# A decoder kernel in which DMA transfers transpose the probabilities of every second unit of the self-attention

## The chip, the cores and the metric

The kernel runs on one core of one Trainium2 chip. The engines of that core are TensorE (PE in the profile; PEld is its weight load), VectorE (DVE), ScalarE (ACT), GpSimd (POOL) and SyncE (SP), which here does nothing but issue DMA transfers. Each has its own queue of instructions, worked off in order, and they meet through semaphores. The metric is the device time of one execution in microseconds (us); the median of three runs counts.

## The reference, cut to what matters

The whole is a six-layer decoder on x (2 batches, 256 rows, width 512) and a context (2 batches, 512 rows, width 512). The change touches only the fourth part, a causal self-attention with 32 heads of width 16:

```python
qkv = hidden_states @ w_attn + b_attn
q, k, v = jnp.split(qkv, 3, axis=-1)
scores = jnp.einsum('bqhd,bkhd->bhqk', q, k) * SCALE
scores = jnp.where(causal[None, None], scores + bias[None], -jnp.inf)
attn = jax.nn.softmax(scores, axis=-1)
out = jnp.einsum('bhqk,bkhd->bqhd', attn, v).reshape(B, S, HIDDEN)
return out @ w_proj + b_proj
```

The product of `attn` with `v` contracts over the keys. TensorE contracts over partitions, and the probabilities come with the queries on the partitions, so each block of them must be transposed first.

## The kernel before

**Stages.** The stages follow each other: the first three layers (to about 108 us of the trace), the self-attention loop (to about 297 us), its output projection, the cross-attention over 8 groups of heads, and the last layer. Only the self-attention loop is changed.

**The loop.** It has 8 rounds (`i` = 0 to 7), the first and the last written out and the six between them in a hardware loop, two rounds a pass. A round has 8 steps, and a step handles one unit (`u` = 0 to 7): one head and one batch, with all 256 queries. Even units belong to batch 0, odd ones to batch 1. Because of the causal mask a unit has 384 columns: 128 queries against 128 keys, and the other 128 queries against 256 keys. Beside its units each round projects 128 rows of the context to the keys and values of the later cross-attention, as three products for each term (L1680 to L1682, called context products below).

**The way of one unit**, with the engines and lines of the profile:
- PE computes its scores (`scores`, L1874 and L1875) into bank 1 (even unit) or 2 (odd unit).
- DVE adds the bias and takes the row maxima (`maxima`, L1372) into `rowp`, and ACT takes the exponentials in place (`exponentials`, L822).
- DVE writes the probabilities as the sum of two fp16 parts into `phl` (`two_parts`, L1334 the high part, L1336 the remainder). There is one such buffer of 2 x 384 columns for even units and one for odd ones.
- PE transposes the six 128x128 blocks of both parts (`transpose_probs`, L1841) into bank 3 (even) or 4 (odd).
- DVE (even units, L1341) or ACT (odd units, L804) copies the transposed parts to `ptb` (`transposed_out`).
- PE multiplies them with `v3` (`probs_values`, L1859); written PV(u) below.

**The order.** It is written by hand. In step u, PE does: the transposes of unit u-2, the scores of unit u, context products, PV(u-2), and in some steps the transposing of stacked queries and keys (L1831) or of the context's keys (L1902). In step u, DVE does: the two parts of unit u-1, the copy of unit u-2 (where u is even), the maxima of unit u, and the sums for the context's keys: L1379 in steps 2 and 4, L1390 in steps 3 and 5. The L1390 of step 3 writes the rows that PE's context products of step 4 wait for (semaphore `k_row`). DVE also reduces the finished outputs (`rows_sum`, L1346) in steps 2 and 6, once PE has done PV(7) and PV(3).

**The semaphores of the change.** `phl_ready` counts units whose two parts stand, `pt_psum` units that PE has transposed, `pt_even` and `pt_odd` units copied to `ptb`, `pv_done` units that are multiplied. `two_parts` waits until the unit two before it has been transposed, because it overwrites its buffer.

**The SP queue.** In each round it waits for the context products of the round before (`kv_done`) and then loads the next 256 KB of context (`ctr`, L401). After the loop come `wpraw` (1 MB), `stg` (1 MB) and the mask.

Of the kernel before, what the change touches and what calls it, by code (L numbers as in the profile page):

```python
# [15 lines left out]
P = 128  # L16
B, S, S2, D = 2, 256, 512, 512
# [24 lines left out]
def decoder_kernel(nc, x, ctx, ctxT, amask, w0T, m0T, qs, wfT, fbias, centT, asg,  # L42
                   waT, ba, wpT, bp, wqT, wkT, wvT, woT, nw, wbT, bb, raT, br, lb, const, out):
    with ExitStack() as st:
# [24 lines left out]
        def sem(name):  # L69
            return st.enter_context(nc.semaphore(name))  # L70
# [230 lines left out]
        pt_psum = sem("pt_psum")  # L301
        pt_even = sem("pt_even")
        pt_odd = sem("pt_odd")
# [64 lines left out]
        def _(sp):  # L368
# [28 lines left out]
            sp.dma_start(bpb[:], bp.partition_broadcast(P)).then_inc(d_bp, 16)  # L397
            with sp.Fori(1, CT // 2) as j:
                for n in range(2):
                    sp.wait_ge(kv_done, j * 8 - 4 + 4 * n)  # L400
                    sp.dma_start(ctr[n], ctile[:, :, bass.ds(j * 2 * P + n * P, P)]).then_inc(d_ctl[n], 16)  # L401
            sp.wait_ge(stacked, 2 * PAIRS)
            sp.dma_start(wpraw[:], wpT.rearrange("(c p) n -> p c n", p=P)).then_inc(d_wp, 16)
            sp.wait_ge(kv_done, 4 * CT - 2)

            wq_g = wqT.rearrange("(c p) n -> p c n", p=P)
            wo_g = woT.rearrange("(h p) n -> p h n", p=P)
            sp.dma_start(stg[:], wq_g[:, :, 0:D]).then_inc(d_stg, 16)
            sp.wait_ge(kv_done, 4 * CT)
# [253 lines left out]
        def _(act):  # L663
# [137 lines left out]
            def transposed_out(i, u):  # L801

                act.wait_ge(pt_psum, i * 8 + u + 1)
                act.activation(ptb[:, 1, :], bank16f[4][:, 0:2 * KQ], ACT.Copy).then_inc(pt_odd, 1)  # L804
# [244 lines left out]
        def _(dve):  # L1049
# [278 lines left out]
            def two_parts(i, u):  # L1328

                dve.wait_ge(ex_done, i * 16 + 2 * u + 2)  # L1330
                if not (isinstance(i, int) and i * 8 + u < 2):
                    dve.wait_ge(pt_psum, i * 8 + (u - 1))
                r = rowp[:, u % 2, :]
                dve.tensor_scalar(phl[:, u % 2, 0, :], r, PSCALE, None, ALU.mult).then_inc(ph_high, 1)  # L1334
                dve.wait_ge(ph_high, i * 8 + u + 1)
                dve.scalar_tensor_tensor(phl[:, u % 2, 1, :], r, PSCALE, phl[:, u % 2, 0, :], ALU.mult,  # L1336
                                         ALU.subtract).then_inc(phl_ready, 1)

            def transposed_out(i, u):
                dve.wait_ge(pt_psum, i * 8 + u + 1)  # L1340
                dve.tensor_copy(ptb[:, 0, :], bank16f[3][:, 0:2 * KQ]).then_inc(pt_even, 1)  # L1341

# [20 lines left out]
            def dve_body(i, first=False):  # L1363
# [31 lines left out]
                for u in range(8):  # L1395
                    if u == 6:
                        rows_sum(i, 0)
                    if u == 2 and not first:
                        rows_sum(i - 1, 1)
                    if u:  # L1400
                        two_parts(i, u - 1)
                    elif not first:
                        two_parts(i - 1, 7)
                    if u % 2 == 0 and u:
                        transposed_out(i, u - 2)
                    elif u == 0 and not first:
                        transposed_out(i - 1, 6)
                    maxima(u)
                    if u in (2, 4):
                        key_sum(u // 2 - 1)  # L1410
                    if u == 6:
                        rows_out(i, 0)
                    if u == 2 and not first:
                        rows_out(i - 1, 1)
                    if u in (3, 5):
                        key_rows(u // 2 - 1)
# [6 lines left out]
            two_parts(CT - 1, 7)  # L1423
            transposed_out(CT - 1, 6)
            rows_sum(CT - 1, 1)
# [245 lines left out]
        def _(pe):  # L1671
# [161 lines left out]

            def transpose_probs(i, u):

                pe.wait_ge(phl_ready, i * 8 + u + 1)
                if not (isinstance(i, int) and i * 8 + u < 2):
                    pe.wait_ge(pt_odd if u % 2 else pt_even, i * 4 + u // 2)
                for part in range(2):
                    for k in range(3):  # L1840
                        ins = pe.transpose(bank16f[3 + u % 2][:, (3 * part + k) * P:(3 * part + k + 1) * P],  # L1841
                                           phl[:, u % 2, part, k * P:(k + 1) * P], idh[:])
                ins.then_inc(pt_psum, 1)

            def probs_values(i, u):
                e, hd, b = u // 4, u // 2 % 2, u % 2
                pe.wait_ge(pt_odd if u % 2 else pt_even, i * 4 + (u // 2 + 1))
                if u % 4 == 0:
# [16 lines left out]
            def pe_body(i, odd, first=False, last=False):  # L1865
# [45 lines left out]
                for u in range(8):  # L1911
                    if u >= 2:
                        transpose_probs(i, u - 2)
                    elif not first:
                        transpose_probs(i - 1, u + 6)
                    scores(u)
# [18 lines left out]
                if last:  # L1935
                    transpose_probs(i, 6)
                    transpose_probs(i, 7)
                    context_half(3, (0, 1))
# [290 lines left out]
```

## Time and profile before

| | |
|---|---|
| runs | 794.13 us median (793.11 to 795.36), 3 runs |
| profiled execution, own time | 793.37 us |
| its span, first to last instruction | 791.5 us, so 1.87 us lie around it |
| PE busy | 737.4 us, 93% of the span |
| DVE busy | 628.9 us, 79% |
| ACT busy | 483.3 us, 61% |
| POOL busy | 332.8 us, 42% |
| mean granted TensorE clock | 0.977 |

The busy shares are of the whole span. The change touches a loop that fills less than a quarter of it, so it must be read from the timeline of one round. In a timeline each row has a start in us from the start of the span, a duration, engine, line, operation and tiles, and in brackets how long the engine stood idle before it and what released it. Matmuls overlap, so the time that one costs is the distance between the starts of it and the next. The granted clock 1.00 is the upper level of TensorE's clock (2.4 GHz), 0.50 the lower (1.2 GHz).

### The profile page before, as it was taken

Reading aid. Unit: us, or ns where it says so; the run is one execution under the profiler, and the core shown is the slowest. Engines: PE = TensorE matmul, PEld = TensorE weight load, DVE = VectorE, ACT = ScalarE, POOL = GpSimd, SP = SyncE. Lnnn points to the kernel's source line nnn. Section 1 sums busy time; section 2 is a strip of 40 time slices with the busy share of each in tenths; the row PEclk is TensorE's granted clock in tenths of the full one; section 3 lists DMA queues with packets and bytes.
Section 4 is the critical chain, followed back from the end, with each engine's and each line's share of the span. In section 5 each row is a group of like instructions: output and inputs, shape, how many; then the busy total and the mean of one; then the engine's idle time right before and its main releaser. Section 6 shows DMA issues by size and latency. Waiting matters only on the chain.

```text
span 791.5 us, 14869 instructions
## 1 busy us (share of the span) xinstructions
PE 737.4 (93%) x4574; PEld 604.4 (76%) x4575; DVE 628.9 (79%) x1643; ACT 483.3 (61%) x1091; POOL 332.8 (42%) x322
## 2 busy tenths in 40 slices
PE   5698989999999978899999999999999999999895
PEld 3255867777777757688888888888888888888784
DVE  4869768888888875788978879779789788798876
ACT  2842447787878863566666576666666675756610
POOL 0255975554545445253432344145234332512323
PEclk9989998999999979999999999999999999999998
DMA  8730200000000112011110110111011101030101
GB/s 317 257 107 21 112 2 14 15 2 13 13 13 13 54 54 80 1 54 55 54 52 3 53 53 0 53 53 53 0 53 53 53 0 53 0 106 1 42 1 54
DMA packets 21844, 39.36 MB, mean 50 GB/s; under 512 B 1776, under 2 KB 6384, under 8 KB 21808
## 3 DMA queue, kind: packets, MB, share of 16 engines
q1 hardware_dynamic: 21808, 38.91, 14.7%
q8 instruction: 19, 0.31, 0.2%
q14 instruction: 17, 0.14, 0.1%
HBM read 37.86 MB, written 1.05 MB: 49 GB/s over the span
## 4 chain that ended last, share of the span: by engine, by line
PE 68%; DVE 14%; ACT 8%; issue 7%; DMA 1%; POOL 1%; DVEq 0%; SPq 0%; POOLq 0%; ACTq 0%
PE bank L1680 17%; PE bank L1682 17%; PE bank L1681 17%; PE bank L2033 7%; ACT rowp L822 2%; DVE ptl L1505 2%; PE bank L1703 2%; PE bank L1841 1%; DVE rowp L1372 1%; PE bank L1831 1%; DVE px L1490 1%; ACT wqh L810 1%; PE bank L1859 1%; PE bank L2001 1%; DVE ptb L1341 1%
## 5 line engine op out<-in xcount | busy, mean ns | idle before, releaser
L948 ACT ACTIVATE px<-px,small 128x512 f32<-128x512 f32 x128 | 91.5, 716 | 121.3 <-DVE small L1490 121.3
L591 POOL TENSOR_TENSOR wol<-stg,woh 128x512 fp32r<-128x512 f32 x32 | 40.5, 1299 | 113.3 <-ACT woh L908 113.3
L1505 DVE TENSOR_TENSOR ptl<-bank,pth 128x512 fp32r<-128x512 f32 x128 | 82.2, 682 | 5.9 <-ACT pth L954 4.7
L606 POOL TENSOR_TENSOR small<-small,half 128x4 f32<-128x4 f32 x32 | 36.1, 1128 | 116.2 <-DVE small L1468 116.2
L1490 DVE CUSTOM_DVE_ANT_0 px<-bank,mk 128x512 f32<-128x512 f32 x128 | 82.7, 681 | 1.6 <-PE bank L1682 1.6
L1680 PE MATMUL bank<-ptl,vh 128*128 128x256 f32 x256 | 75.1, 293 | 5.6 <-DVE ptl L1505 3.7
L822 ACT ACTIVATE rowp<-rowp,nrm 128x128 f32<-128x128 f32 (+1 forms) x128 | 57.1, 448 | 36.4 <-DVE nrm L1372 35.5
L1682 PE MATMUL bank<-pth,vh 128*128 128x256 f32 x256 | 72.6, 284 | 0.0
L1681 PE MATMUL bank<-pth,vl 128*128 128x256 f32 x256 | 72.6, 284 | 0.0
L2033 PE MATMUL bank<-cst,px 128*128 128x128 f32 x512 | 70.2, 278 | 1.3 <-DVE px L1499 1.1
L954 ACT ACTIVATE pth<-bank 128x512 fp32r<-128x512 f32 x128 | 69.6, 597 | 1.6 <-PE bank L2033 0.7
L1499 DVE TENSOR_SCALAR px<-px,small 128x512 f32<-128x512 f32 x128 | 62.3, 487 | 4.5
L2033 PEld LDWEIGHTS bank<-cst,px 128*128 128x128 f32 x512 | 57.6, 142 | 5.8 <-DVE px L1499 3.3
L1510 DVE TENSOR_TENSOR otl<-bank,oth 128x256 fp32r<-128x256 f32 x64 | 26.9, 421 | 38.2 <-ACT oth L959 37.8
L1680 PE MATMUL bank<-kl,qth 128*128 128x512 f32 x128 | 55.8, 436 | 0.6 <-DVE qtl L1480 0.5
L1680 PEld LDWEIGHTS bank<-ptl,vh 128*128 128x128 f32 x256 | 48.9, 191 | 8.6 <-issue 7.4
L1680 PE MATMUL bank<-wql,xth 128*128 128x512 f32 x128 | 51.1, 399 | 0.7 <-ACT yb L926 0.7
L1680 PE MATMUL bank<-wol,oth 128*128 128x512 f32 x128 | 50.4, 394 | 1.0 <-issue 1.0
L1681 PE MATMUL bank<-wqh,xtl 128*128 128x512 f32 x128 | 50.5, 395 | 0.0
L1682 PE MATMUL bank<-kh,qth 128*128 128x512 f32 x128 | 50.5, 394 | 0.0
L1682 PE MATMUL bank<-wqh,xth 128*128 128x512 f32 x128 | 50.4, 394 | 0.0
L1682 PE MATMUL bank<-woh,oth 128*128 128x512 f32 x128 | 50.0, 391 | 0.0
(254 smaller groups left out, 2197.6 us busy)
## 6 DMA issues: line engine op xcount, KB each, us to landing
stg<-in_wqT SPq DMA_DIRECT2D x8, 1024.0 KB, 5.6
stg<-in_woT SPq DMA_DIRECT2D x8, 1024.0 KB, 5.2
waraw<-in_waT SPq DMA_DIRECT2D x1, 3072.0 KB, 15.2
ctxn<-in_ctx SPq DMA_DIRECT2D x2, 1024.0 KB, 12.7
ctr<-in_ctxT SPq DMA_DIRECT2D x8, 256.0 KB, 2.8
wkraw<-in_wkT SPq DMA_DIRECT2D x1, 2048.0 KB, 7.8
wvraw<-in_wvT SPq DMA_DIRECT2D x1, 2048.0 KB, 7.8
m<-in_m0T SPq DMA_DIRECT2D x2, 512.0 KB, 3.9
```

The source lines that it names most:

```text
L591: pool.tensor_tensor(wol[:, j, :], stg[:, j, :], woh[:, j, :].bitcast(F32), ALU.subtract)\
L606: pool.tensor_tensor(qpw[:, 4 * slot:4 * slot + 4], qss[:, 4 * slot:4 * slot + 4], half[:, 0:4], ALU.pow)\
L822: act.activation(r, r, ACT.Exp, scale=-1.0, bias=nrm[:, 2 * (u % 2) + q:2 * (u % 2) + q + 1], accum_out=zsum[:, z:z + 1]).then_inc(ex_done, 1)
L948: act.activation(px[k][:], px[k][:], ACT.Exp, scale=-1.0, bias=xmx[:, k:k + 1], accum_out=xz[:, k:k + 1]).then_inc(s_exp, 1)
L954: act.activation(pth[:, :, q * P:(q + 1) * P], bank[2 + q][:].rearrange("p (k q) -> p k q", q=P), ACT.Copy).then_inc(p_high, 1)
L1490: dve.tensor_tensor_reduce(px[k][:], of[:], mk[:, q, :], -1.0, 3e38, ALU.add, ALU.min, xmx[:, k:k + 1]).then_inc(s_max, 1)
L1499: dve.tensor_scalar(px[k][:], px[k][:], xzi[:, k:k + 1], None, ALU.mult).then_inc(p_norm, 1)
L1505: dve.tensor_tensor(ptl[:, :, cols], bank[2 + q][:].rearrange("p (k q) -> p k q", q=P), pth[:, :, cols].bitcast(F32), ALU.subtract).then_i ...
L1680: pe.matmul(into, lh, rl, start=first, stop=False)
L1681: pe.matmul(into, ll, rh, start=False, stop=False)
L1682: return pe.matmul(into, lh, rh, start=False, stop=last)
L2033: ins = pe.transpose(bank[2 + q][:, n * P:(n + 1) * P], px[k][:, n * P:(n + 1) * P], ident)
```

## The change

In the self-attention loop the even units no longer go through PE, bank 3 and DVE. A new helper `transpose_even` on SP waits for `phl_ready` of the unit, then for `pv_done` of the even unit before it (whose product reads the same half of `ptb`), and issues one transposing DMA transfer from `phl` to `ptb`: 128 partitions by 768 fp16 columns, 192 KB, as six blocks of 128 columns. It raises `d_pt` by 16 when it has landed. PE waits for `d_pt` ahead of PV of an even unit, and DVE waits for it ahead of `two_parts` of the next even unit. Odd units are handled as before; their counts on `pt_psum` are halved.

SP's loop gets one body per round (`sp_round`): the load of `ctr` comes ahead of the first transfer of a round. In the last round `wpraw` is loaded ahead of the transfer of unit 0 and `stg` ahead of that of unit 6.

The diff, cut to its core:

```diff
+            def transpose_even(i, u):
+                sp.wait_ge(phl_ready, i * 8 + u + 1)
+                if not (isinstance(i, int) and i * 8 + u < 2):
+                    sp.sem_inc(sp_passed, 1)
+                    sp.wait_ge(pv_done, i * 8 + (u - 1))
+                    sp.sem_inc(sp_passed, 1)
+                sp.dma_start_transpose(ptb[:, 0, :].rearrange("p (a q) -> p a q", q=P),
+                                       phl[:, 0].rearrange("p a k -> p (a k)")).then_inc(d_pt, 16)
+
+            def sp_round(i, odd, first=False, last=False):
+                for u in range(0, 8, 2):
+                    if u == 0 and not first and not last:
+                        sp.wait_ge(kv_done, i * 4)
+                        sp.dma_start(ctr[1 - odd], ctile[:, :, bass.ds(i * P + P, P)]).then_inc(d_ctl[1 - odd], 16)
+                    if u == 0 and last:
+                        sp.wait_ge(stacked, 2 * PAIRS)
+                        sp.dma_start(wpraw[:], wpT.rearrange("(c p) n -> p c n", p=P)).then_inc(d_wp, 16)
+                    if u == 6 and last:
+                        sp.wait_ge(kv_done, 4 * CT - 2)
+                        sp.dma_start(stg[:], wq_g[:, :, 0:D]).then_inc(d_stg, 16)
+                    transpose_even(i, u)
...
             def transposed_out(i, u):
 
-                act.wait_ge(pt_psum, i * 8 + u + 1)
+                act.wait_ge(pt_psum, i * 4 + u // 2 + 1)
...
                 if not (isinstance(i, int) and i * 8 + u < 2):
-                    dve.wait_ge(pt_psum, i * 8 + (u - 1))
+                    if u % 2:
+                        dve.wait_ge(pt_psum, i * 4 + u // 2)
+                    else:
+                        dve.wait_ge(d_pt, 16 * (i * 4 + u // 2))
...
-            def transposed_out(i, u):
-                dve.wait_ge(pt_psum, i * 8 + u + 1)
-                dve.tensor_copy(ptb[:, 0, :], bank16f[3][:, 0:2 * KQ]).then_inc(pt_even, 1)
...
             def probs_values(i, u):
                 e, hd, b = u // 4, u // 2 % 2, u % 2
-                pe.wait_ge(pt_odd if u % 2 else pt_even, i * 4 + (u // 2 + 1))
+                if u % 2:
+                    pe.wait_ge(pt_odd, i * 4 + (u // 2 + 1))
+                else:
+                    pe.wait_ge(d_pt, 16 * (i * 4 + (u // 2 + 1)))
...
                 for u in range(8):
-                    if u >= 2:
-                        transpose_probs(i, u - 2)
-                    elif not first:
-                        transpose_probs(i - 1, u + 6)
+                    if u % 2 and u > 1:
+                        transpose_odd(i, u - 2)
+                    elif u == 1 and not first:
+                        transpose_odd(i - 1, 7)
                     scores(u)
```

On PE, in step 4 of a round of the loop, before (L1841 is the transposing of unit 2, L1859 PV(2)):

```order
L1841 MATMUL bank<-idh,phl 128x128 [waits pt_even,phl_ready]
L1841 MATMUL bank<-idh,phl 128x128 x5
...
L1874 MATMUL bank<-kza,qt_110 128x128 [waits mx_done]
L1875 MATMUL bank<-kza,qt_110 128x256
L1680 MATMUL bank<-wvl,cth_103 128x512 [waits k_row]
...
L1859 ISA [waits pt_even]
L1859 MATMUL bank<-v_93,ptb 128x48 x4
...
L1902 MATMUL bank<-cst,yb 128x128 [waits b0_free,k_row]
```

and now (L1891 and L1892 are the scores, L1694 the first context product, L1876 PV(2), L1919 the keys):

```order
L1891 MATMUL bank<-kza,qt_110 128x128 [waits mx_done]
L1892 MATMUL bank<-kza,qt_110 128x256
L1694 MATMUL bank<-wvl,cth_103 128x512 [waits k_row]
...
L1876 ISA [waits d_pt]
L1876 MATMUL bank<-v_93,ptb 128x48 x4
...
L1919 MATMUL bank<-cst,yb 128x128 [waits b0_free,k_row]
```

The step begins with the scores, the six transposes are gone, and PV(2) waits for the transfer.

On DVE, in steps 4 and 5, before (L1334 and L1336 are the two parts of units 3 and then 4, L1341 the copy of unit 2):

```order
L1334 TENSOR_SCALAR phl<-rowp 128x384 [waits pt_psum,ex_done]
L1336 SCALAR_TENSOR_TENSOR phl<-rowp,phl 128x384 [waits ph_high]
L1341 COPY ptb<-bank 128x768 [waits pt_psum]
...
L1372 ISA rowp,nrm<-bank,bias 128x128 [waits bias_ready]
...
L1379 TENSOR_REDUCE nrm<-yb 128x4 [waits k_square]
L1382 TENSOR_SCALAR nrm<-nrm 128x4 [waits k_add]
...
L1334 TENSOR_SCALAR phl<-rowp 128x384 [waits pt_psum,ex_done]
```

and now:

```order
L1357 TENSOR_SCALAR phl<-rowp 128x384 [waits pt_psum,ex_done]
L1359 SCALAR_TENSOR_TENSOR phl<-rowp,phl 128x384 [waits ph_high]
...
L1391 ISA rowp,nrm<-bank,bias 128x128 [waits bias_ready]
...
L1398 TENSOR_REDUCE nrm<-yb 128x4 [waits k_square]
L1401 TENSOR_SCALAR nrm<-nrm 128x4 [waits k_add]
...
L1355 REGISTER_ALU [waits ex_done]
L1357 TENSOR_SCALAR phl<-rowp 128x384 [waits d_pt]
```

The copy is gone, and the high part of the even unit 4 waits for the transfer of unit 2.

On SP, in a round of the loop, now (before there were only the two rows with the `ctr` load):

```order
L415 ISA [waits kv_done]
L415 DMA ctr_100<-in_ctxT 128x4x128
L403 ISA
L406 REGISTER_ALU [waits phl_ready]
L408 DMA_TRANSPOSE ptb<-phl 128x6x128 [waits pv_done]
L403 REGISTER_ALU
L408 DMA_TRANSPOSE ptb<-phl 128x6x128 [waits phl_ready,pv_done]
```

The last two rows come three times. One queue now carries the loads and the transfers, in this order.

## Rows read from the trace of the kernel before

**Rows 1.** Timeline of PE in a steady round (start, duration, engine, line, work).

```profile
start us, us, engine line op out<-in xcount [idle before <-releaser]
...
200.97 0.50 PE L1841 MATMUL bank<-idh,phl 128*128 128x128 f16 x6
201.27 0.31 PE L1874 MATMUL bank<-kza,qt 128*128 128x128 f32 x1
...
203.07 0.35 PE L1859 MATMUL bank<-v,ptb 128*128 x6
...
208.54 0.32 PE L1859 MATMUL bank<-v,ptb 128*128 x6
...
211.49 0.51 PE L1841 MATMUL bank<-idh,phl 128*128 128x128 f16 x6 [0.46 <-DVE phl L1336]
...
212.64 0.50 PE L1680 MATMUL bank<-wvl,cth 128*128 128x512 f32 x1 [0.36 <-DVE yb L1390]
...
213.91 0.40 PE L1682 MATMUL bank<-wvh,cth 128*128 128x512 f32 x1
214.41 0.34 PE L1859 MATMUL bank<-v,ptb 128*128 x6
...
219.83 0.32 PE L1859 MATMUL bank<-v,ptb 128*128 x6
```

**Rows 2.** Timeline of DVE in the same round.

```profile
202.38 0.54 DVE L1341 COPY ptb<-bank 128x768 f16<-128x768 f16 x1
202.85 0.28 DVE L1372 CUSTOM_DVE_ANT_0 rowp<-bank,bias 128x128 f32<-128x128 f32 x1
...
204.76 0.56 DVE L1336 SCALAR_TENSOR_TENSOR phl<-rowp,phl 128x384 f16<-128x384 f32 x1
...
206.25 0.56 DVE L1346 TENSOR_REDUCE orow<-bank 128x128 f32<-128x384 f32 x1 [0.39 <-PE bank L1859]
...
210.71 0.72 DVE L1336 SCALAR_TENSOR_TENSOR phl<-rowp,phl 128x384 f16<-128x384 f32 x1
...
211.91 0.68 DVE L1390 TENSOR_TENSOR yb<-bank,nrm 128x512 f32<-128x512 f32 x1
...
216.02 0.56 DVE L1336 SCALAR_TENSOR_TENSOR phl<-rowp,phl 128x384 f16<-128x384 f32 x1
...
221.22 0.63 DVE L1336 SCALAR_TENSOR_TENSOR phl<-rowp,phl 128x384 f16<-128x384 f32 x1
```

**Rows 3.** Timeline of PE, the scores of unit 0 in round 1.

```profile
132.60 0.31 PE L1874 MATMUL bank<-kza,qt 128*128 128x128 f32 x1
```

**Rows 4.** Timeline of PE: scores of unit 0, PV(2) and PV(4) in the last round.

```profile
269.35 0.31 PE L1874 MATMUL bank<-kza,qt 128*128 128x128 f32 x1
...
281.68 0.32 PE L1859 MATMUL bank<-v,ptb 128*128 128x48 bf16 x6 [0.62 <-DVE ptb L1341]
...
287.88 0.42 PE L1859 MATMUL bank<-v,ptb 128*128 128x48 bf16 x6 [2.10 <-DVE ptb L1341]
```

**Rows 5.** Timeline of DVE in the last round, the second part of unit 2.

```profile
280.60 0.56 DVE L1336 SCALAR_TENSOR_TENSOR phl<-rowp,phl 128x384 f16<-128x384 f32 x1
```

**Rows 6.** Busy time by stretch, with the granted clock (column PEclk).

```profile
core 0: us, PE busy (x) PEld busy (x) DVE busy (x) ACT busy (x) POOL busy (x), PEclk, DMA share, GB/s
202.50:225.00 22.50, 21.38 (x184) 16.82 (x183) 18.94 (x66) 17.83 (x49) 11.67 (x15) 1.00 0.04 11
...
288.00:290.00 2.00, 2.00 (x16) 1.90 (x15) 1.82 (x10) 1.94 (x6) 0.36 (x1) 0.50 0.00 0
```

**Rows 7.** The page's part 6: transfers, KB each, median us from issue to landing.

```profile
ctr<-in_ctxT SPq DMA_DIRECT2D x8, 256.0 KB, 2.8
...
out<-xr SPq DMA_DIRECT2D x4, 256.0 KB, 2.0
```

**Rows 8.** The tile ctr: SP's time for one issue (min, median, max in ns).

```profile
L401 SPq DMA_DIRECT2D ctr<-in_ctxT x6: 373/373/396, 131.7 to 245.6; - x6
```

**Rows 9.** The tile ptb: DVE's copies of the even units (ns).

```profile
L1341 DVE COPY ptb<-bank x32: 543/548/551, 116.8 to 292.2; 128x768 f16<-128x768 f16 x32
```

More of the change, by code:

```diff
@@ L301, in decoder_kernel @@
         pt_psum = sem("pt_psum")
-        pt_even = sem("pt_even")
+        d_pt = sem("d_pt")
+        sp_passed = sem("sp_passed")
         pt_odd = sem("pt_odd")
@@ L397, in _ @@
             sp.dma_start(bpb[:], bp.partition_broadcast(P)).then_inc(d_bp, 16)
[L398 to L404, printed above, removed]
             wq_g = wqT.rearrange("(c p) n -> p c n", p=P)
             wo_g = woT.rearrange("(h p) n -> p h n", p=P)
-            sp.dma_start(stg[:], wq_g[:, :, 0:D]).then_inc(d_stg, 16)
+            def transpose_even(i, u):
[18 more added lines that the diff above has]
+                    transpose_even(i, u)
+            sp_round(0, 0, first=True)
+            with sp.Fori(0, CT // 2 - 1) as j:
+                sp_round(j * 2 + 1, 1)
+                sp_round(j * 2 + 2, 0)
+            sp_round(CT - 1, 1, last=True)
             sp.wait_ge(kv_done, 4 * CT)
@@ L1403, in dve_body @@
                         two_parts(i - 1, 7)
[L1404 to L1407, printed above, removed]
                     maxima(u)
@@ L1423, in _ @@
             two_parts(CT - 1, 7)
-            transposed_out(CT - 1, 6)
             rows_sum(CT - 1, 1)
@@ L1832, in transpose_stack, with transpose_odd @@
                 ins.then_inc(b0_full, 1)
-            def transpose_probs(i, u):
+            def transpose_odd(i, u):
                 pe.wait_ge(phl_ready, i * 8 + u + 1)
                 if not (isinstance(i, int) and i * 8 + u < 2):
-                    pe.wait_ge(pt_odd if u % 2 else pt_even, i * 4 + u // 2)
+                    pe.wait_ge(pt_odd, i * 4 + u // 2)
                 for part in range(2):
                     for k in range(3):
-                        ins = pe.transpose(bank16f[3 + u % 2][:, (3 * part + k) * P:(3 * part + k + 1) * P],
-                                           phl[:, u % 2, part, k * P:(k + 1) * P], idh[:])
+                        ins = pe.transpose(bank16f[4][:, (3 * part + k) * P:(3 * part + k + 1) * P],
+                                           phl[:, 1, part, k * P:(k + 1) * P], idh[:])
                 ins.then_inc(pt_psum, 1)
@@ L1935, in pe_body @@
                 if last:
-                    transpose_probs(i, 6)
-                    transpose_probs(i, 7)
+                    transpose_odd(i, 7)
                     context_half(3, (0, 1))
```

## The prediction

> **What bounds the kernel now.** I read first the busy time by stretch. In a steady round PE is busy 21.38 of 22.50 us and DVE 18.94, at the full clock [rows 6]: PE leads, but not alone. The scores of unit 0 start at 132.60 in round 1 and at 269.35 in round 7 [rows 3, 4], so a round takes 136.75 / 6 = 22.8 us.
>
> The timelines of PE and DVE show how the two hand the lead over. PE runs without a gap from step 0 to PV(7); there DVE's sum of rows has waited 0.39 us for it, at 206.25 [rows 2]. From there DVE leads: it works through to L1390 at 211.91, and PE has stood 0.46 us for the parts of unit 2 (211.49) and 0.36 us for L1390 (212.64) [rows 1, 2]. Then PE leads again. Its context products start 1.27 us / 5 = 0.25 us apart (212.64 to 213.91), so it was through with them at 214.16, but PV(2) starts at 214.41: 0.25 us for the copy of unit 2 on DVE [rows 1]. After that PE works almost without a gap to step 7.
>
> **What is removed.** Per round, four sets of transposes on PE and four copies on DVE. A set costs PE 201.27 - 200.97 = 0.30 us [rows 1]. A copy is busy for 0.548 us, 32 of them [rows 9], but the next instruction starts after 202.85 - 202.38 = 0.47 us [rows 2], and this is what it costs. Along the path above lie: the set of unit 6 in step 0, 0.30; the copy of unit 0 in DVE's stretch, 0.47; the wait at PV(2), 0.25; the set of unit 4 in step 6, 0.30. That is 1.3 us a round. The set of unit 0 and the set of unit 2 lie ahead of a wait of PE for DVE and give nothing of their own; the copies of units 2, 4 and 6 lie where DVE is not the last (after them ACT and PE are). If the transfers cost nothing, a round takes 22.8 - 1.3 = 21.5 us. ACT's work is unchanged.
>
> **What is added: the latency of a transfer.** Call L the time from the end of the second part of an even unit to the moment at which PE may start its PV: the signal to SP, SP's two waits and two semaphore increments, the issue, the transfer, its completion. How much of it is covered is read from the end of L1336 to the start of PV, 8 steps of one round:
> - unit 0: 204.76 + 0.56 = 205.32 to 208.54, 3.2 us
> - unit 2: 210.71 + 0.72 = 211.43 to 214.41, 3.0 us
> - unit 4: 216.02 + 0.56 = 216.58 to 219.83, 3.25 us
> - unit 6: 221.22 + 0.63 = 221.85 to the next round's 203.07 + 22.8 = 225.87, 4.0 us [rows 1, 2]
>
> In the changed kernel unit 2 loses the 0.25 us that PE waited, so 2.7 us are covered, and any excess goes straight onto the path, because PE leads from there. Unit 0 has a cushion: PE stands for DVE after it anyway (0.46 + 0.36 and the 0.30 of the removed set), so about 4.3 us are covered. For unit 4 the transfer must also wait for PV(2); a late PV(2) moves PV(4) with it, and I take 4.3 us. Unit 6: 4.0 us. So
>
> round = 21.5 + (L - 2.7) + (L - 4.0) + 2 x (L - 4.3), each bracket only where positive.
>
> A second chain gives nearly the same: DVE may overwrite `phl` of even units only after the transfer, so four times a round L and the two parts (0.4 + 0.56, with the signal 1.1) follow each other: a round is at least 4 x (L + 1.1). Who waits behind DVE's new wait: the maxima of the next unit, so ACT, so PE. The break-even of the loop is at L = 4.0.
>
> **How large is L?** No row shows a transposing transfer, so I bound it. From below: 256 KB took 2.0 us to HBM and 2.8 us from it [rows 7]; 192 KB as plain copies would be near these, with a quarter of a microsecond for SP's waits, L = 2.3 to 3.1. From above: if the six blocks go one after the other, each at the cost of a whole small transfer, 6 x 2.0 = 12 us. Between them: one issue keeps SP for 0.373 us [rows 8]. If a transposing transfer has to be issued block by block, with all blocks in flight together, the last one is issued five issues later: 5 x 0.373 = 1.9, plus 2.8, plus 0.5 for signal, waits and increments = 5.2 us. I take this value. The plain rows move whole rows of 512 bytes or more to the partition that they are read for; here every fp16 element changes partition, and a price at the lower end would mean that this is free. If the blocks go one after the other but pay the completion once, I count half a small transfer for each further one: 2.8 + 5 x 1.0 + 0.5 = 8.3 us, the third rival below. My range for L is 2.5 to 8.3.
>
> Neither end is excluded by a row, and a gain is not either.
>
> The Trainium skill speaks on both sides. Its page "VectorE: DVE Perf Modes" (The three transpose paths) gives 1309 ns for one 128x128 bf16 block by DMA and 390 ns on TensorE. By it six blocks in a row would be 7.9 us, and the sum would come out near the third rival's; the trace has 0.30 us for six blocks together on TensorE, less than the page's 390 ns for one, and no block by DMA.
>
> **The clock.** At L = 5.2 PE would stand about 2.5 us ahead of PV(2). In the last round a wait of 2.10 us, ending at 287.88 [rows 4], was followed by work at the lower level, 0.50 in the stretch after it [rows 6]. So I expect a spell at 1.2 GHz in each round. If it covers half of the 5.4 us between PV(2) and PV(4) (214.41 to 219.83 [rows 1]), that work costs some 3 us more, and the later waits of the round are shorter by 1 us: 2 us net.
>
> **First and last round.** In the last round step 4 has half the context products, and the cover is thinner: unit 2 stands at 280.60 + 0.56 = 281.16 and PV(2) started at 281.68 [rows 4, 5], 0.5 us later. L = 5.2 makes it 4.7 us late, but the 2.10 us that PE waited for the copy of unit 4 [rows 4] go: +3 us. The first round has few context products too; I count the same, so +6 us for both. The load of `wpraw` ahead of unit 0 there is covered by its 4.3 us. The `ctr` load of 2.8 us stands ahead of unit 0 in SP's queue but is issued with step 0 and has landed before unit 0's parts stand.
>
> **The sum.** At L = 5.2 a round is 21.5 + 2.5 + 1.2 + 0.9 + 0.9 = 27.0 by the first chain and 25.2 by the second. The brackets of the first overlap in part (an earlier wait makes the later ones shorter), so I take 26.4, and 28.4 with the clock. Six rounds: 6 x (28.4 - 22.8) = 33.6. With 6 for the ends: 39.6 us. The profiled execution's own time is 793.37, so 833. The median of the runs is 0.8 us above it, which changes nothing here.
>
> **Rivals.**
> 1. The transfer is as fast as a plain one (faster). Place: the wait ahead of PV(2); it decides at L = 4.0 and at about 3.9 with the ends. For it: the rows for 256 KB are 2.0 and 2.8 us, and DMA is idle (share 0.04 [rows 6]). At L up to 2.7 a round gives back 1.3: 793.4 - 7.8 = 785.6, and 784 if the first round gains too. At L = 3.3: 6 x 0.7 = 4.2, the ends cost 1: 790. Against it: everything that a transposition adds to a copy has to fit into 1 us. The page "Advanced Engine Details and Errata" of the Trainium skill (X-Bar Transpose (TRN2)) says that transposing DMAs are as fast as regular ones. By that rule this rival would win, and no row here shows it. Chance 0.30.
> 2. It meets the break-even, L = 3.8 to 4.1: within 0.3%. Chance 0.08.
> 3. The blocks are worked one after the other, L = 8.3 (slower still). Then the second chain rules: 4 x (8.3 + 1.1) = 37.6 us a round, PE and DVE mostly idle, 6 x 14.8 = 89, ends 10: 892. For it: one queue, one issuer, six blocks. Against it: 16 DMA engines that share nothing else at that time. Chance 0.15.
> 4. The change doesn't do what it says because SP comes late: it is held by `kv_done` or `stacked` ahead of unit 0. Against it: `kv_done` of the round before is complete in its step 7, two steps before unit 0's parts. If it cost 1 us once a round, the time would be 6 us more, inside the range.
>
> **How the numbers follow.** The forecast, L from 4.2 to 7, has 0.47 and its own range, 797 to 865. With the third rival that makes slower by over 0.3% (about what a measurement of this kernel can tell from no change) 0.62, faster 0.30, same 0.08. The range for 8 in 10 reaches from the first rival, at 784, to the third, at 892; beyond it lie L over 8 and a loss of clock in all rounds.
>
> **What would show it.** In the profile after: the time from issue to landing of the `ptb` transfers, which is the disputed number; SP's own time for one of them (0.4 us would speak for the first rival, 2 us or more for block by block); PE idle ahead of PV(2) with the DMA as releaser, 2 to 3 us; DVE idle ahead of the high part of even units; PEclk under 1.00 within the loop; scores of unit 0 some 28 us apart instead of 22.8. If landing takes under 3.5 us, the forecast falls, and the gain must appear as 0.3 us fewer on PE in step 0 and 6 and 0.47 us fewer on DVE ahead of L1390. If L is as estimated and the round is still under 25 us, my path through PV(2) is wrong.

## The result and the profile after

| | |
|---|---|
| before | 794.1 us median (792.37 to 795.36), 8 runs |
| after | 787.64 us median (785.60 to 790.45), 8 runs |
| ratio | 0.9927, 95% interval 0.9913 to 0.9942 |
| profiled execution after | 787.23 us, its span 785.1 us, so 2.13 us around it |
| forecast | 833, range 784 to 892; the first rival had 784 to 790 |

The kernel became faster by 6.5 us. The forecast did not come true; its first rival did: the transfer lands about as fast as a plain one. The same kernel was measured twice more, with ratios of 0.9956 and 0.9945 (below), so the gain is 3 to 6.5 us. That is under 1%, but in each of the three comparisons the interval lies below 1.

First the page of the kernel after: the span, part 1, and the row of part 6 on the transfers.

```profile
span 785.1 us, 14499 instructions
...
PE 723.4 (92%) x4383; PEld 589.7 (75%) x4383; DVE 617.4 (79%) x1611; ACT 483.7 (62%) x1091; POOL 332.0 (42%) x322
...
ptb<-phl SPq DMA_TRANSPOSE x32, 2.7
```

Then the tile `ptb`, with SP's own time for an issue (min, median, max in ns) and the landing:

```profile
L408 SPq DMA_TRANSPOSE ptb<-phl x32: 1211/1213/1315, 112.8 to 282.9; - x32
...
DMA to landing us min/median/max: 2.7/2.7/4.4
```

This is the disputed number. 192 KB land 2.7 us after the issue, about as the 256 KB of `ctr` do (2.8 us [rows 7]). SP is busy 1.21 us for it, against 0.373 us for a plain load [rows 8], and those 1.21 us lie inside the 2.7. With the signal from DVE and SP's waits ahead of it (0.24 us at unit 0) and PE's start behind it, L is about 3.05 us.

The timeline of PE over one steady round, which answers to [rows 1]. The L1891 are the scores of unit 0 of this round and the next, the L1876 PV(7) of the round before, then PV(0), PV(2) and PV(4), and L1694 is the first context product of step 4:

```profile
197.02 0.30 PE L1891 MATMUL bank<-kza,qt 128*128 128x128 f32 x1
...
201.32 0.32 PE L1876 MATMUL bank<-v,ptb 128*128 x6
...
204.20 0.34 PE L1876 MATMUL bank<-v,ptb 128*128 x6 [0.31 <-DMA ptb<-phl]
...
208.13 0.50 PE L1694 MATMUL bank<-wvl,cth 128*128 128x512 f32 x1 [0.94 <-DVE yb L1409]
...
209.97 0.34 PE L1876 MATMUL bank<-v,ptb 128*128 x6 [0.18 <-DMA ptb<-phl]
...
215.00 0.32 PE L1876 MATMUL bank<-v,ptb 128*128 x6
...
218.86 0.32 PE L1891 MATMUL bank<-kza,qt 128*128 128x128 f32 x1
```

And of DVE in the same round: the second parts of units 0 and 2, and the sum that PE's context products wait for [rows 2].

```profile
200.51 0.56 DVE L1359 SCALAR_TENSOR_TENSOR phl<-rowp,phl 128x384 f16<-128x384 f32 x1
...
206.20 0.72 DVE L1359 SCALAR_TENSOR_TENSOR phl<-rowp,phl 128x384 f16<-128x384 f32 x1
...
207.40 0.68 DVE L1409 TENSOR_TENSOR yb<-bank,nrm 128x512 f32<-128x512 f32 x1
```

From the end of unit 0's parts (201.07) to PV(0) are 3.13 us, and from the end of unit 2's (206.92) to PV(2) 3.05 us. Both PVs start as the transfer lands, with short waits of PE (0.31, 0.18 us). L1409 follows the second part of unit 2 after 207.40 - 206.20 = 1.20 us, as before (211.91 - 210.71). PE's wait for it has grown from 0.36 to 0.94 us, since PE no longer has the set of unit 2 ahead of it, nor the 0.46 us for which it waited before that set.

The waits of the loop say the same for rounds 1 to 6 (us in total, times, longest):

```profile
PE bank L1694 <- DVE yb L1409: 5.2, 5, 1.4
PE bank L1876 <- DMA ptb<-phl: 4.7, 13, 1.4
PE bank L1876 <- ACT ptb L824: 1.2, 6, 0.2
DVE phl L1357 <- DMA ptb<-phl: 0.4, 1, 0.4
```

PE waits 0.8 us a round for the transfers and 0.9 us for L1409. DVE hardly waits for them at all.

Busy time, two rounds (columns as in [rows 6]):

```profile
130.03:153.29 23.26, 20.60 (x162) 15.77 (x162) 17.94 (x63) 18.00 (x51) 11.66 (x17) 1.00 0.24 51
153.29:175.03 21.74, 19.99 (x162) 15.57 (x162) 18.30 (x62) 18.09 (x50) 11.66 (x16) 1.00 0.25 40
```

A round now takes 21.6 to 22.1 us, apart from one of 23.26, and the clock stays at its upper level, in the other four rounds too. PE is busy some 20.1 us of it, DVE 18. The DMA share has gone from 0.04 to 0.25.

**Where the 6.4 us of the two profiled spans come from** (791.5 and 785.1). The second scores of unit 0 (of 256 columns) start at 109.79, 132.75, ..., 269.5 before and at 108.0, 130.03, ..., 262.22 after. Rounds 1 to 6 give 136.75 - 132.19 = 4.6 us, round 0 gives 0.9, and what follows the start of round 7 takes 0.9 us more (522.0 and 522.9). The last 1.8 us arose ahead of the loop, where nothing is changed: over the profiled runs here the loop starts between 108.0 and 112.5. So the loop is worth 4.6 us in this pair of traces, and differences of 1 or 2 us between two medians can come from what lies ahead of the loop.

The mean of rounds 2 to 6 is used from here on, because round 1 holds a costly late transfer in two of the three traces of the kernel after (see the end) and round 0 differs between them by 1.5 us. Before it is 22.74, after 21.79 us (21.79 and 22.13 in the other two traces): 0.95 us gained a round. This mean leaves something out: over rounds 1 to 6, late transfers included, the three traces have 22.03, 22.04 and 22.10 against 22.79, so there the gain is 0.7 to 0.8 us a round.

### The profile page after: what moved, and what is told of

Its sections match the earlier page's. It is cut to its first block, busy times and chain, and to the rows that moved or that the text cites. A ratio compares the mean times of both kernels' runs of the same rounds, so it can differ in the third digit from the quotient of the medians.

```text
span 785.1 us, 14499 instructions
## 1 busy us (share of the span) xinstructions
PE 723.4 (92%) x4383; PEld 589.7 (75%) x4383; DVE 617.4 (79%) x1611; ACT 483.7 (62%) x1091; POOL 332.0 (42%) x322
## 3 DMA queue, kind: packets, MB, share of 16 engines
HBM read 37.86 MB, written 1.05 MB: 50 GB/s over the span
## 4 chain that ended last, share of the span: by engine, by line
PE 59%; DVE 14%; ACT 10%; issue 7%; DMA 5%; POOL 4%; SPq 1%; DVEq 0%; ACTq 0%; POOLq 0%
PE bank L1694 15%; PE bank L1696 15%; PE bank L1695 15%; PE bank L2049 7%; DMA ptb<-phl 3%; DVE ptl L1519 2%; DMA ctxn<-in_ctx 2%; PE bank L1845 1%; ACT wqh L830 1%; DVE px L1504 1%; ACT rowp L842 1%; POOL wkl L502 1%; ACT px L968 1%; DVE phl L1357 1%; PE bank L1876 1%
## 5 line engine op out<-in xcount | busy, mean ns | idle before, releaser
L1694 PE MATMUL bank<-ptl,vh 128*128 128x256 f32 x256 | 74.8, 292 | 6.4 <-DVE ptl L1519 3.7
L1694 PE MATMUL bank<-kl,qth 128*128 128x512 f32 x128 | 55.7, 435 | 0.7 <-DVE qtl L1494 0.7
L1694 PEld LDWEIGHTS bank<-ptl,vh 128*128 128x128 f32 x256 | 48.6, 190 | 9.7 <-issue 8.4
L1694 PE MATMUL bank<-wql,xth 128*128 128x512 f32 x128 | 51.1, 399 | 0.7 <-ACT yb L946 0.7
L1694 PE MATMUL bank<-wol,oth 128*128 128x512 f32 x128 | 50.4, 394 | 1.0 <-issue 1.0
```

Source lines behind the costliest of these rows:

```text
L1694: pe.matmul(into, lh, rl, start=first, stop=False)
```

## The experiments

### The latency, raised by a known amount

If the round follows L as the prediction's formula says, then the fault in it is the value of L. Two kernels lengthen L with an extra transposing transfer from the same `phl` into an unused tile, ahead of each real one. In the first SP issues it (three blocks) and goes on (the diff is cut; SP also waits until the extra transfer of the unit before has landed):

```diff
+                sp.dma_start_transpose(scr[:, 0:3 * P].rearrange("p (a q) -> p a q", q=P),
+                                       phl[:, 0, 0, 0:3 * P]).then_inc(d_scr, 16)
                 sp.dma_start_transpose(ptb[:, 0, :].rearrange("p (a q) -> p a q", q=P),
```

> The changed kernel, but ahead of each real transfer SP issues another transposing transfer of three of the six blocks into unused memory. Its issue delays the real one by about 0.75 us, so L = 3.8. Theory (round = 21.5 + (L - 2.7)): a round is 22.8 us, 0.75 more, and the time 793. Rival (cushions cover it): under 789. The issue time of three blocks beside 1.21 us for six also tells whether the cost grows by block: 0.79 if it is 0.37 and 0.14 a block, 1.2 if it is fixed.

In the second it has one block, and SP waits until it has landed:

```diff
+                sp.dma_start_transpose(scr[:, 0:1 * P].rearrange("p (a q) -> p a q", q=P),
+                                       phl[:, 0, 0, 0:1 * P]).then_inc(d_scr, 16)
+                sp.wait_ge(d_scr, 16 * (k + 1))
```

> The changed kernel, but ahead of each real transfer SP issues a transposing transfer of one block into unused memory and waits until it has landed. L becomes about 3.05 + 2.2 = 5.3 us, which is the value that the prediction had taken. If the prediction's path formula was right and only L was off, a round is 26.4 us without a loss of clock and 28.4 with it, and the time 820 to 833. Rival (only the chain through the buffer of the parts holds, 4 x (L + 1.1)): 25.6 us a round and about 812, at the full clock.

The added transfer in the first kernel (three blocks), from the tile that it writes:

```profile
L414 SPq DMA_TRANSPOSE scr<-phl x32: 1179/1181/1277, 115.9 to 306.7; - x32
```

In the second kernel (one block), then its landing over a stretch of the loop, and what PE and DVE waited for from 132 to 262 us:

```profile
L414 SPq DMA_TRANSPOSE scr<-phl x32: 1107/1109/1236, 114.6 to 326.7; - x32
```

```profile
scr<-phl SPq DMA_TRANSPOSE x13, 2.2
```

```profile
PE bank L1887 <- DMA ptb<-phl: 26.5, 16, 2.6
DVE phl L1368 <- DMA ptb<-phl: 12.6, 10, 1.7
```

PV(2) and the second part of unit 2 in a steady round, first of the kernel with three blocks, then of the one that waits:

```profile
220.13 0.72 DVE L1368 SCALAR_TENSOR_TENSOR phl<-rowp,phl 128x384 f16<-128x384 f32 x1
...
225.35 0.34 PE L1885 MATMUL bank<-v,ptb 128*128 x6 [1.63 <-DMA ptb<-phl]
```

```profile
202.83 0.78 DVE L1370 SCALAR_TENSOR_TENSOR phl<-rowp,phl 128x384 f16<-128x384 f32 x1
...
209.03 0.34 PE L1887 MATMUL bank<-v,ptb 128*128 x6 [2.54 <-DMA ptb<-phl]
```

The added issue costs 1.18 us, where I had expected some 0.75, so the first kernel has L = 4.5 and not 3.8, and takes 811 us and not 793. In the second kernel the added block lands after 2.2 us. L is read from the end of the parts to a PV that waits for its transfer, the round is the mean of rounds 2 to 6:

| | L | round by the recorded formula | round measured | time, ratio to before |
|---|---|---|---|---|
| after | 3.05 | 21.85 | 21.79 | 787.64, 0.9927 |
| three blocks ahead | 4.49 | 24.16 | 24.14 | 811.36, 1.023 (1.0205 to 1.0255) |
| one block, waited for | 5.45 | 28.0, less 0.6 for overlap | 27.34 | 832.16, 1.0516 (1.0478 to 1.0553) |

The formula holds within 0.1 us at all three, at 5.45 with the 0.6 us that the prediction took off for brackets that overlap (27.0 to 26.4). The expectation's rival, by which only the chain through `phl` holds, would give 4 x (5.45 + 1.1) = 26.2 us there. The rounds are not the whole time: of the 16.6 us by which the first kernel's span exceeds the one before (808.1 and 791.5), 9.6 lie in rounds 1 to 6, 2.5 in round 0, 3.2 from round 7 on and 1.4 ahead of the loop. At L = 5.45 the kernel takes 832.16 us, so a transfer of the latency that I forecast would have given about the time that I forecast. That hit is partly luck, though. Rows by round of the second kernel:

```profile
164.20:191.96 27.76, 21.65 (x162) 16.85 (x162) 17.78 (x63) 18.16 (x50) 11.52 (x16) 0.94 0.23 43
191.96:219.31 27.35, 20.62 (x162) 15.79 (x162) 17.80 (x63) 17.95 (x49) 11.27 (x16) 1.00 0.20 43
219.31:245.94 26.63, 21.74 (x162) 16.96 (x162) 17.76 (x63) 18.15 (x49) 11.40 (x16) 0.94 0.21 44
```

PE lost clock there (0.94, a spell at the lower level), and was busy 1.1 us longer for the same work, but the round was no longer: 26.63 and 27.76 us at 0.94, 27.35 at 1.00. In the last of these rounds PE does not wait for the transfer of unit 4, in the one at 1.00 it waits 1.05 us: the slow work fills time in which PE would have waited. My 2 us a round for the clock were wrong. The ends went the other way: round 0 took 3.7 us more than before and the stretch from round 7 on 6.4 more (528.4 against 522.0), 10 in all instead of 6.

### The removed work, put back

Three kernels put back what the change removed, with results that nothing reads. Beside them the kernel after runs once more. First PE's transposes of the even units alone, into bank 3 (DVE waits for them too before it overwrites `phl`, as in the kernel before):

```diff
+                for part in range(2):
+                    for k in range(3):
+                        ins = pe.transpose(bank16f[3][:, (3 * part + k) * P:(3 * part + k + 1) * P],
+                                           phl[:, 0, part, k * P:(k + 1) * P], idh[:])
+                ins.then_inc(pe_even, 1)
```

> The changed kernel, but PE still transposes the parts of the even units into bank 3 at the old places; nobody reads them. Theory (0.30 us a set, two of the four sets of a round on the path, in steps 0 and 6; the other two ahead of a wait of PE for DVE): a round 0.6 us longer than the changed kernel's, 22.6, and the time 791. Rival (PE leads everywhere): 1.2 us a round, 795. Rival (PE's work is hidden behind DVE and the transfers): 0 to 0.1, 788.

Then a sum over bank 3 of nearly the copy's duration, at the four places of the copies, without a wait for PE:

```diff
+                dve.tensor_reduce(scr[:], bank[3][:, 0:KQ].rearrange("p (a k) -> p a k", k=3), AX_X, ALU.add)
```

> The changed kernel, but DVE does work as long as the removed copy at the old places (a sum over bank 3 with 384 columns in, 0.56 us busy as L1346 is, 0.47 to the next instruction); nobody reads it. Theory (of the four copies only that of unit 0, ahead of L1390, is on the path): a round 0.47 us longer, 22.5, and the time 790.5. Rival (DVE leads for most of the round): 1.4 to 1.9 us a round, 796 to 799.

Then both, with the waits between them:

> Both kept, with their semaphores between PE and DVE as in the kernel before; only that PV of even units waits for the transfer and not for the copy. Theory (the terms add up: 0.6 + 0.47 on 22.0): a round of 23.1 us, 0.3 above the kernel before, whose wait of 0.25 us for the copy is replaced by one for the transfer, and the time 794 to 796. Rival (the gain came from the transfer arriving earlier than the copy did): under 22.6 and 791.

> The changed kernel once more, beside the three below on the same chip, so that differences of 3 us can be told. A round of 22.0 us (23.3 in one of them, where a transfer took 4.4 us instead of 2.7), 787.6 us.

The row of the sum that stands for the copy answers to [rows 9], 0.549 against 0.548 us:

```profile
L1364 DVE TENSOR_REDUCE scr<-bank x31: 543/549/553, 118.8 to 295.7; 128x128 f32<-128x384 f32 x31
```

Distances between the scores of successive units, mean of rounds 2 to 6 in us:

| | 0-1 | 1-2 | 2-3 | 3-4 | 4-5 | 5-6 | 6-7 | 7-0 | round |
|---|---|---|---|---|---|---|---|---|---|
| before | 2.99 | 2.63 | 2.18 | 2.78 | 3.64 | 2.66 | 2.68 | 3.17 | 22.74 |
| after | 2.76 | 2.31 | 2.93 | 1.86 | 4.18 | 2.28 | 2.65 | 2.82 | 21.79 |
| PE's sets kept | 2.69 | 2.63 | 2.21 | 2.68 | 3.70 | 2.67 | 2.63 | 3.12 | 22.33 |
| DVE's copies kept | 3.05 | 2.44 | 3.09 | 1.87 | 4.27 | 2.28 | 2.97 | 2.83 | 22.81 |
| both kept | 2.82 | 2.82 | 2.49 | 2.76 | 3.74 | 2.66 | 2.68 | 3.16 | 23.12 |

- PE's sets are worth 22.33 - 21.79 = 0.54 us, two of them, as the prediction had (0.30 each, in steps 0 and 6).
- The copies are worth 22.81 - 21.79 = 1.02 us, where one of 0.47 was expected. The table shows where: 0.58 from the scores of unit 0 to those of unit 3, of it 0.29 right behind the scores of unit 0, where the copy of unit 6 stands, and the rest around the copy of unit 0; 0.09 at unit 4 (the copy of unit 2); 0.32 at unit 6 (the copy of unit 4). The copies of units 6, 2 and 4 I had put where "DVE is not the last".
- Both together cost 1.33 us, less than the two alone (1.56), since each hides a part of the other.
- With both kept and the transfers in use, a round is 0.38 us longer than before. What the transfers bring with them, waits and semaphores, costs about 0.4 us, and the change gives 1.33 - 0.38 = 0.95. Of the 0.38, 0.31 arise between the scores of units 2 and 3, where PV(0) stands, and 0.10 between those of 4 and 5, at PV(2); the other steps cancel. PE's own waits for the transfers show only 0.2 us a round there, so what the rest is stays open:

```profile
PE bank L1899 <- DMA ptb<-phl: 1.1, 6, 0.2
```

The times agree: 791.96 us, ratio 0.9983 (0.9964 to 1.0001), for PE's sets; 797.39, 1.0059 (1.0036 to 1.0082), for both; the kernel after beside them 790.08, 0.9956 (0.9939 to 0.9973). The copies alone took 801.27, 1.0087 (1.0057 to 1.0116), more than both together, which the rounds don't say. In that profiled execution rounds 0 and 1 took 23.89 and 24.55 us (22.83 and 23.20 with both kept), and the stretch from round 7 on took 527.4 us against 523.2. A part of the latter is a late transfer: that of unit 6, issued at 273.33, lands after 4.5 us, and PE waits for it at the start of round 7, where the scores of units 0 and 1 are 5.3 us apart instead of 2.7:

```profile
277.90 0.32 PE L1884 MATMUL bank<-v,ptb 128*128 128x48 bf16 x6 [1.97 <-DMA ptb<-phl]
```

How many of the six runs have such a transfer is not known, and the rest of the difference stays open.

### The wait taken off the path

If the 0.4 us are PE's wait for the transfers, then PV of the even units one step later should take them away. No transfer is changed; PE only asks later:

```diff
-                    if u >= 2:
+                    if u % 2 and u > 1:
+                        probs_values(i, u - 3)
                         probs_values(i, u - 2)
-                    elif not first:
-                        probs_values(i - 1, u + 6)
+                    elif u == 1 and not first:
+                        probs_values(i - 1, 6)
                         probs_values(i - 1, 7)
```

> The changed kernel with PV of each even unit moved one step later on PE, so that it stands directly ahead of PV of the odd unit after it. The transfers then have over 5 us of cover instead of 2.7. In the changed kernel a transfer takes 3.05 us from the parts to PV and a round 22.0 us (787.6 us in all). Theory (the part of the transfer beyond 2.7 us lies on the path, 0.35 us a round): a round falls to 21.6 and the time to about 785.5. Rival (the waits ahead of PV(0) and PV(2) are incidental, DVE or ACT would hold the round anyway): 22.0 and 787.6.

> PV of every even unit one step later, once more, beside the changed kernel on the same chip. Theory (0.35 us a round gained, but PE's idle time gathers ahead of L1409 and TensorE drops to the lower clock in some rounds, which then take 1 us more): steady rounds of 21.4 us at clock 1.00 and some of 22.4 at 0.92, so 0 to 2 us below the changed kernel. Rival (the clock has nothing to do with it, the late PV are in the way): rounds of 22.4 us also at clock 1.00.

> The changed kernel beside the two below on the same chip. Steady rounds of 21.8 us, about 789 us.

Measured: 787.11 us, ratio 0.992 (0.9905 to 0.9934), and 786.68, ratio 0.993 (0.9906 to 0.9953), beside which the kernel after gave 789.44, ratio 0.9945 (0.9926 to 0.9964). PE's waits over rounds 1 to 6 of the repeated run, and two of its rounds:

```profile
PE bank L1694 <- DVE yb L1409: 8.7, 6, 1.5
PE bank L1855 <- DVE phl L1359: 0.3, 1, 0.3
PE bank L1876 <- ACT ptb L824: 0.3, 1, 0.3
```

```profile
197.40:218.80 21.40, 19.82 (x162) 15.91 (x162) 18.25 (x62) 17.97 (x51) 12.01 (x17) 1.00 0.23 49
218.80:239.80 21.00, 19.40 (x161) 15.87 (x162) 18.29 (x62) 17.76 (x49) 11.63 (x16) 1.00 0.23 50
```

The wait for the transfers is gone, and the round is 21.24 us, 0.55 less than after (a little more than the 0.38 that the transfers cost above); the first run has 21.78, with two slow rounds that are shown below. But the wait for L1409 has grown from 5.2 to 8.7 us in the six rounds: DVE's chain up to L1409 is the next bound, and it took back 0.6 us a round. The first run of the same kernel shows what can come on top:

```profile
153.68:175.12 21.44, 19.75 (x163) 15.89 (x162) 17.73 (x63) 18.28 (x52) 12.03 (x16) 1.00 0.24 51
175.12:197.48 22.36, 20.84 (x162) 17.02 (x162) 18.34 (x62) 17.69 (x49) 11.35 (x15) 0.92 0.28 47
...
239.94:262.60 22.66, 21.18 (x163) 17.15 (x162) 18.51 (x62) 17.86 (x49) 11.66 (x16) 0.92 0.22 46
```

Two of six rounds had a spell at the lower level and were 1 us longer, with PE busy 1.1 us more. Unlike at L = 5.45, PE does not wait for any transfer in these rounds. Its one long wait, for L1409, ends ahead of the spell: at 185.92 in the first of them, after 1.45 us, and the row of PEclk reads 0.94 from 186 to 187 us and 0.50 from 187 on. So there is little waiting behind it in which the slow work could be hidden. That the wait brought the spell on is not shown: the repeated run waits just as long (8.7 us in six rounds in both) and stays at 1.00. This version has the lowest medians of all kernels run here, but its intervals overlap with those of the kernel after, and it is not shown to be faster.

With only the PVs of units 0 and 2 moved, the gain should have stayed:

> The changed kernel with PV of units 0 and 2 alone one step later; units 4 and 6 have 3.4 us of cover and do not wait for their transfer of 3.05 us. Theory: the same 0.35 us a round as with all four moved, 21.4 us, and less idle time in one piece, so no drop of the clock: 2 us below the changed kernel beside it. Rival: the four moved together were needed, or the drop of the clock comes from the wait for L1409 alone: 21.8 us or drops as with four.

It took 793.33 us, ratio 0.9998 (0.9981 to 1.0015): the whole gain is gone. Ten of its 13 runs took 790.66 to 796.53 us and three, the profiled one among them, 803 to 805. The trace therefore does not stand for the ten, and why they are slower than with all four PVs moved stays open. The mean granted clock alone does not explain it: at 0.979 and 0.980 two of them took 790.66 and 791.18 us, while with all four moved a run at 0.972 took 785.16.

### All units by DMA

```diff
-                for u in range(0, 8, 2):
+                for u in range(8):
...
-                sp.dma_start_transpose(ptb[:, 0, :].rearrange("p (a q) -> p a q", q=P),
-                                       phl[:, 0].rearrange("p a k -> p (a k)")).then_inc(d_pt, 16)
+                sp.dma_start_transpose(ptb[:, u % 2, :].rearrange("p (a q) -> p a q", q=P),
+                                       phl[:, u % 2].rearrange("p a k -> p (a k)")).then_inc(d_pto if u % 2 else d_pt, 16)
```

> The changed kernel, but the odd units are transposed by transfers too (their own semaphore): no transposes of probabilities on PE and no copies on ACT in the loop. Theory (what counts is the cover, about 3.0 us for odd units, and 0.3 us for each set of transposes on the path): two more sets go from the path and 0.3 us of excess comes in for two units: 21.6 us a round, 785. Rival (one queue with a transfer every 2.7 us, each 2.7 us under way, makes them wait for each other): L over 3.5, 23 us a round or more, 793 or more.

It took 794.68 us, ratio 1.0017 (0.9997 to 1.0037). The tile `ptb`, and SP in the last round:

```profile
L409 SPq DMA_TRANSPOSE ptb<-phl x64: 1211/1212/2289, 114.6 to 288.1; - x64
```

```profile
262.44 4.39 SPq L409 DMA_TRANSPOSE ptb<-phl  x2
267.04 0.41 SPq L419 DMA_DIRECT2D wpraw<-in_wpT  x1
267.85 16.99 SPq L409 DMA_TRANSPOSE ptb<-phl  x6
```

Its rounds 2 to 6 take 21.75 us, no less than after (21.79), though PE is relieved of four more sets and ACT of four copies a round. What PE no longer works it waits in part: over rounds 1 to 6, 7.7 us for transfers and 5.7 for DVE's sum (after: 4.7 and 5.2), and in round 6 the clock was at 0.92 and the round took 22.62. The stretch from round 7 on takes 525.3 us against 522.9. There the transfers of units 0 and 1 run beside the 1 MB of `wpraw`, issued at 267.04 (behind the transfer of unit 7; in the kernel after at 262.23, 4 us ahead of unit 0's), and 5.7 and 6.3 us pass from their parts to their PVs. In the kernel after 3.0 us pass at unit 0. The transfer of unit 6, issued 0.95 us behind the 1 MB of `stg`, lands after 5.6 us. PE at PV(0):

```profile
273.37 0.32 PE L1872 MATMUL bank<-v,ptb 128*128 128x48 bf16 x6 [2.54 <-DMA ptb<-phl]
```

The stretch explains some 2.4 us. By the ratios the kernel lies 5 to 7 us above the kernel after, so most of it stays open; the profiled run, at 791.1 us, is also one of the fastest of twelve.

## Why the prediction was wrong, point by point

- **The step that failed is the size of L.** The prediction had "5 x 0.373 + 2.8 + 0.5 = 5.2 us". Measured was 3.05. An issue costs SP 1.21 us for six blocks, 1.18 for three, 1.11 for one: about 1.1 us, and 0.02 on average for each further block. Blocks are not issued at the price of a plain load each. And the plain landing of 2.8 us must not be added to the issue, because the 2.7 us contain it. The bound from below, "2.3 to 3.1", held the truth; I took the upper middle with the reason that a price near the lower end "would mean that this is free". That reason was wrong here: apart from the longer issue, which lies inside the 2.7 us, the transposing added nothing that the landing shows, though no plain transfer of 192 KB was measured beside it.
- **What L does to a round was right.** The formula met the rounds at L = 3.05, 4.49 and 5.45 (table above), and the sign turns between the first two. That fits the recorded 4.0; where between them it turns was not measured.
- **The net of a round at L = 3.05 was right by two misses that cancel.** The sets and copies were to give 0.3 + 0.47 + 0.3 = 1.07 us and measured 1.33: PE's sets 0.54 for 0.6, DVE's copies 1.02 for 0.47. That "the copies of units 2, 4 and 6 lie where DVE is not the last" fell for units 4 and 6. The latency was to cost 0.35, less the 0.25 us that PE no longer waits for the copy at PV(2), so 0.10, and measured 0.38, by the difference of two rounds and not by a wait. Net 0.97 expected, 0.95 measured: the two misses cancel by luck.
- **The place of the wait was right.** PV(2) waits in the trace; PV(0) waits 0.31 us as well, but PE then stands 0.94 us for L1409. Late transfers show the cushion at work: that of unit 0 in round 2, issued at 157.30, landed after 3.8 us, PE waited 1.36 us, and the round took 21.74 us. With both kinds of work put back, though, the step of PV(0) did cost 0.31 us (above).
- **The clock** was named as 2 us a round and cost nothing at L = 3.05, where all six rounds stand at 1.00 (in the third trace of this kernel one of six has 0.93), and nearly nothing at 5.45. It was wrong to take the price of slow work in full where the engine has waits left to absorb it.
- **The ends** were 6 us at L = 5.2 and 10 at 5.45; at 3.05 they cancel (0.9 gained in round 0, 0.9 lost from round 7 on).
- **The first rival** had 785.6 for L up to 2.7 and 790 for 3.3. Interpolated for 3.05 it is 788.2; the medians were 787.6, 790.1 and 789.4. What it needed, that "everything that a transposition adds to a copy has to fit into 1 us", holds. The Trainium skill's page "Advanced Engine Details and Errata" (X-Bar Transpose (TRN2)) had said that transposing DMAs are as fast as regular ones, and the landing agrees (2.7 us for 192 KB, 2.6 to 2.9 for the 256 KB of `ctr` in the loop). The 1309 ns for one 128x128 bf16 block by DMA on the Trainium skill's page "VectorE: DVE Perf Modes" (The three transpose paths) did not hold here as a time to landing, neither alone nor times six: one fp16 block landed after 2.2 us and six after 2.7.
- **The third rival** (blocks one after the other, L = 8.3) is excluded by the same two numbers, and **the fourth** (SP late) by SP's rows: the `ctr` load is issued at 196.91, the first transfer of the round at 201.31, 0.24 us after its parts.

## What to carry to other kernels

Before pricing a new kind of transfer by adding pieces, ask which pieces overlap, and find the one quantity on which the sign hangs. Here one latency decided, with the break-even at 4.0 us by the formula; the rows of plain transfers of nearly the same size were the better guide to it than a sum of pieces that no row showed. The way from latency to round time, read from the gaps between producer and consumer, was good to 0.1 us at three latencies of this loop, with help from two misses that cancel at the smallest. A relieved engine gives only what the next chain allows: four more sets off PE brought nothing.

## What the runs showed of the hardware

**How a transfer spends its time.** The DMA view of 168.5 to 170.5 us after, 40 slices of 0.05 us; SP issued it at 167.78 and was done at 168.99.

```profile
GB/s 0 0 0 0 0 0 0 0 5 77 138 205 220 225 220 225 225 205 220 215 195 230 210 195 225 230 195 139 83 31 20 0 0 0 0 0 0 0 0 0
DMA packets 800, 0.20 MB, mean 98 GB/s; under 512 B 800, under 2 KB 800, under 8 KB 800
```

Data move from 168.9 to 170.05, at about 220 GB/s for most of it, in 800 packets under 512 bytes. So SP's issue takes 1.2 us, the data 1.1, and the remaining 0.4 us lie between the last data and the landing. The Trainium skill's page "Advanced Engine Details and Errata" (X-Bar Transpose (TRN2)) states 350 to 400 GB/s for such transfers; these small ones reached 220. At this size the issue costs as much as the data.

**Late transfers.** In the three profiled runs of the kernel after, five of 96 transfers land after 3.8 to 4.4 us instead of 2.7. The DMA view of 144 to 150 us, round 1 of the kernel after, and PE there:

```profile
q8 instruction: 1, 0.02, 1.0%
q14 instruction: 2, 0.02, 1.0%
...
ptb<-phl SPq DMA_TRANSPOSE x1, 4.4
```

```profile
149.30 0.35 PE L1876 MATMUL bank<-v,ptb 128*128 x6 [1.05 <-DMA ptb<-phl]
```

The window holds packets of the two instruction queues beside the transfer. In each of the five cases a packet of queue 8 starts 1.2 to 2.4 us after the issue of the transfer, so while it is under way. A packet of queue 14 alone did not delay one: in the third run it starts at 148.09, 0.7 us after the issue at 147.43, and the transfer lands after 2.7 us (view of 147 to 148.5 us):

```profile
q14 instruction: 1, 0.01, 1.3%
...
ptb<-phl SPq DMA_TRANSPOSE x1, 2.7
```

Nor does every packet of queue 8: with both kinds of work put back, one starts 2.3 us after the issue at 156.61, and the transfer lands after 2.7 us. So that packets of queue 8 hold a transfer back is read from coincidences, and was not tried.

What a late transfer costs depends on the unit. The one of unit 4 in round 1 (issued at 144.78) falls in the round of 23.26 us instead of 21.74; the second run has the same, with 23.25. Unit 0 has the cushion: late by 1.1 and 1.6 us in round 2 of the first two runs, it falls in rounds of 21.74 and 21.87 us. In the third run it is late by as much, PE waits 1.85 us, and the round takes 23.38 us, there with the clock at 0.93.
